# The last feed-forward tile quantised in three pieces, turned by DMA, with three down products in separate PSUM banks

## The edit

Only the last tile (31) is handled in another way; all other tiles keep theirs.

- Each chunk of its h is quantised by itself as soon as it is there: its own block scales, its own row unit (late_unit), its own rounding. GpSimd multiplies by the scales for the first two chunks, VectorE for the third.
- The high and low halves are written to h_h and h_l, and transposing DMAs, two for each chunk, bring them to hTh and hTl. The fp32 transposes on TensorE and the evictions from their PSUM banks are gone.
- Each chunk has its own down product, in one of the three PSUM banks that the transposes used, and its own scaled addition to the residual tile (three in place of one), since the row units differ.
- In VectorE's program the residual of tile 30 moves behind the quantising of the last piece. The store of tile 30 is issued behind the last transposes.
- In the attention part twelve semaphores of one helper job become five; the order of its instructions stays.

```diff
@@ -233,7 +233,8 @@
                              "w_step_done", "w_sum_done", "w_round_done", "w_q_done"))
         wT_ps, wT_hi, wT_lo = sem("wT_ps"), sem("wT_hi"), sem("wT_lo")
 
-        L = {n: sem("last_" + n) for n in ("amax", "scale", "inv", "x", "abs", "sum", "round", "out", "q", "ps", "hi", "lo")}
+        L = {n: sem("last_" + n) for n in ("steps", "abs", "ps", "hi", "lo")}
+        LAST_AMAX, LAST_SCALE, LAST_INV, LAST_OUT, LAST_X, LAST_SUM, LAST_ROUND, LAST_Q = range(1, 9)
 
         block = ctx.enter_context(nc.Block())
 
...
@@ -1059,6 +1062,14 @@
         def width(c):
             return CHUNKS[c][1] * P
 
+        def chunk_blocks(c):
+            return slice(cols(c).start // BLOCK, cols(c).stop // BLOCK)
+
+        LATE_SCALE, LATE_MAX, LATE_BLOCK_INV, LATE_EXP, LATE_X, LATE_UNIT, LATE_INV, LATE_NSCALE, LATE_FACTOR, LATE_SUM, LATE_NEG = range(1, 12)
+
+        def late_step(c, step):
+            return 11 * c + step
+
         @block.sync
         def _(sp):
             def by_chunk(ap):
@@ -1078,7 +1089,7 @@
                 sp.dma_start_transpose(by_chunk(hTl[:, a, :]), h_l[:]).then_inc(hT_in[a], 16)
 
             def store(t):
-                sp.wait_ge(S["out"], t + 1)
+                sp.wait_ge(S["out"], t + 1 if t < LAST else LAST + NC)
                 sp.dma_start(A["out"][bass.ds(t * P, P), :], tile(t)).then_inc(stored, 16)
 
             turn_z(1, 1)
@@ -1092,8 +1103,17 @@
                 if past(t, 2):
                     store(t - 2)
 
+            def turn_late(c):
+                sp.wait_ge(S["down"], LAST - 1)
+                sp.wait_ge(S["late_hi"], c + 1)
+                sp.dma_start_transpose(by_chunk(hTh[:, LAST % 2, cols(c)]), h_h[:, cols(c)]).then_inc(late_in[c], 16)
+                sp.wait_ge(S["late_lo"], c + 1)
+                sp.dma_start_transpose(by_chunk(hTl[:, LAST % 2, cols(c)]), h_l[:, cols(c)]).then_inc(late_in[c], 16)
+
             for t in range(TILES):
                 step(t, t % 2, t // 2)
+            for c in range(NC):
+                turn_late(c)
             store(LAST - 1)
             store(LAST)
             sp.wait_ge(stored, 16 * TILES)
@@ -1145,7 +1165,18 @@
                 h_quantise(t, 0)
                 h_quantise(t, 1)
 
-            over_tiles(pool, step, tail=2)
+            def late_quantise(c):
+                pool.wait_ge(S["late_steps"], late_step(c, LATE_NEG))
+                pool.wait_ge(S["h_lo"], 2 * LAST)
+                at = chunk_blocks(c)
+                nc.gpsimd.tensor_tensor(blocks(h_q[:, cols(c)]), blocks(h_neg[:, cols(c)]),
+                                        block_scalars(h_nscale[:, at], at.stop - at.start), ALU.mult).then_inc(S["late_q"], 1)
+
+            def last_step(t, a):
+                for c in range(NC - 1):
+                    late_quantise(c)
+
+            over_tiles(pool, step, last_step, tail=2)
 
         @block.scalar
         def _(act):
@@ -1192,10 +1223,14 @@
                     act.wait_ge(*landed)
                 nc.scalar.activation(h_h[:, halves[i]], h_q[:, halves[i]], ACT.Copy).then_inc(S["h_hi"], 1)
 
+            def late_magnitude(c):
+                act.wait_ge(S["late_steps"], late_step(c, LATE_X))
+                nc.scalar.activation(h_abs[:, cols(c)], h_x[:, cols(c)], ACT.Abs, scale=STEP).then_inc(S["late_abs"], 1)
+
             def late_high(c):
-                act.wait_ge(S["late_ps"], c + 1)
-                act.wait_ge(S["down"], LAST - 1)
-                nc.scalar.activation(hTh[:, LAST % 2, cols(c)], late_ps[c][:, 0:width(c)], ACT.Copy).then_inc(S["late_hi"], 1)
+                act.wait_ge(S["late_q"], c + 1)
+                act.wait_ge(hT_in[1 - LAST % 2], LANDED * PAIRS)
+                nc.scalar.activation(h_h[:, cols(c)], h_q[:, cols(c)], ACT.Copy).then_inc(S["late_hi"], 1)
 
             ln_sum(1, 1)
             ln_square(1, 1)
@@ -1228,9 +1263,20 @@
                 h_magnitude(t, 0)
                 h_magnitude(t, 1)
 
-            over_tiles(act, step, tail=2)
-            for c in range(NC):
-                late_high(c)
+            def last_step(t, a):
+                gate(t, a, 0)
+                h_high(t - 1, 0, (hT_in[a], LANDED * (PAIRS - 1)))
+                h_high(t - 1, 1, None)
+                gate(t, a, 1)
+                late_magnitude(0)
+                gate(t, a, 2)
+                late_high(0)
+                late_magnitude(1)
+                late_high(1)
+                late_magnitude(2)
+                late_high(2)
+
+            over_tiles(act, step, last_step, tail=2)
 
         @block.vector
         def _(dve):
@@ -1327,10 +1373,52 @@
                     dve.wait_ge(*landed)
                 nc.vector.tensor_tensor(h_l[:, halves[i]], h_q[:, halves[i]], h_h[:, halves[i]], ALU.subtract).then_inc(S["h_lo"], 1)
 
+            def late_scale(c):
+                at, unit = chunk_blocks(c), slice(c, c + 1)
+                n = at.stop - at.start
+                dve.wait_ge(S["h_amax"], NC * LAST + c + 1)
+                nc.vector.tensor_scalar(h_scale[:, at], h_amax[:, at], 1 / 6, 1e-12, ALU.mult, ALU.max).then_inc(S["late_steps"], 1)
+                nc.vector.tensor_reduce(late_max[:, unit], h_amax[:, at], AX.X, ALU.max).then_inc(S["late_steps"], 1)
+                dve.wait_ge(S["late_steps"], late_step(c, LATE_SCALE))
+                nc.vector.reciprocal(h_inv[:, at], h_scale[:, at]).then_inc(S["late_steps"], 1)
+                dve.wait_ge(S["late_steps"], late_step(c, LATE_MAX))
+                nc.vector.tensor_scalar(late_exp[:, unit].bitcast(I32), late_max[:, unit].bitcast(I32), EXPONENT, None,
+                                        ALU.bitwise_and).then_inc(S["late_steps"], 1)
+                dve.wait_ge(S["late_steps"], late_step(c, LATE_BLOCK_INV))
+                nc.vector.tensor_tensor(blocks(h_x[:, cols(c)]), blocks(h[:, cols(c)]), block_scalars(h_inv[:, at], n),
+                                        ALU.mult).then_inc(S["late_steps"], 1)
+                dve.wait_ge(S["late_steps"], late_step(c, LATE_EXP))
+                nc.vector.tensor_scalar(late_unit[:, unit], late_exp[:, unit], 2.0 ** -100, None, ALU.max).then_inc(S["late_steps"], 1)
+                dve.wait_ge(S["late_steps"], late_step(c, LATE_UNIT))
+                nc.vector.reciprocal(late_inv[:, unit], late_unit[:, unit]).then_inc(S["late_steps"], 1)
+                dve.wait_ge(S["late_steps"], late_step(c, LATE_INV))
+                nc.vector.tensor_scalar(h_nscale[:, at], h_scale[:, at], late_inv[:, unit], -H_SCALE, ALU.mult, ALU.mult).then_inc(S["late_steps"], 1)
+                nc.vector.tensor_scalar(late_factor[:, unit], late_unit[:, unit], K["gates"][:, 1:2], None, ALU.mult).then_inc(S["late_steps"], 1)
+
+            def late_round(c):
+                dve.wait_ge(S["late_abs"], c + 1)
+                nc.vector.scalar_tensor_tensor(out=h_x[:, cols(c)], in0=h_abs[:, cols(c)], scalar=STEP_MIN, in1=h_x[:, cols(c)],
+                                               op0=ALU.max, op1=ALU.add).then_inc(S["late_steps"], 1)
+                dve.wait_ge(S["late_steps"], late_step(c, LATE_SUM))
+                nc.vector.scalar_tensor_tensor(out=h_neg[:, cols(c)], in0=h_abs[:, cols(c)], scalar=STEP_MIN, in1=h_x[:, cols(c)],
+                                               op0=ALU.max, op1=ALU.subtract).then_inc(S["late_steps"], 1)
+
+            def late_quantise(c):
+                at = chunk_blocks(c)
+                dve.wait_ge(S["late_steps"], late_step(c, LATE_NEG))
+                nc.vector.tensor_tensor(blocks(h_q[:, cols(c)]), blocks(h_neg[:, cols(c)]),
+                                        block_scalars(h_nscale[:, at], at.stop - at.start), ALU.mult).then_inc(S["late_q"], 1)
+
             def late_low(c):
                 dve.wait_ge(S["late_hi"], c + 1)
-                nc.vector.tensor_tensor(hTl[:, LAST % 2, cols(c)], late_ps[c][:, 0:width(c)], hTh[:, LAST % 2, cols(c)],
-                                        ALU.subtract).then_inc(S["late_lo"], 1)
+                dve.wait_ge(hT_in[1 - LAST % 2], LANDED * PAIRS)
+                nc.vector.tensor_tensor(h_l[:, cols(c)], h_q[:, cols(c)], h_h[:, cols(c)], ALU.subtract).then_inc(S["late_lo"], 1)
+
+            def late_residual(c):
+                dve.wait_ge(S["late_down"], c + 1)
+                dve.wait_ge(S["out"], LAST + c)
+                nc.vector.scalar_tensor_tensor(out=tile(LAST), in0=late_ps[c][:], scalar=late_factor[:, c:c + 1], in1=tile(LAST),
+                                               op0=ALU.mult, op1=ALU.add).then_inc(S["out"], 1)
 
             def scale_out(t, a):
                 wait_past(dve, S["out"], t)
@@ -1379,11 +1467,31 @@
                 if past(t, 1):
                     residual(t - 1)
 
-            over_tiles(dve, step)
+            def last_step(t, a):
+                scale_out(t - 1, 1 - a)
+                hidden(t, a, 0)
+                h_block_max(t, 0)
+                h_low(t - 1, 0, (hT_in[a], LANDED * (PAIRS - 1)))
```

(77 more changed lines are left out.)

## The program it belongs to

```python
def fp4_quant_dequant(x):            # blocks of 16 along the last dim
    scale = max(jnp.max(jnp.abs(xb), axis=-1) / 6.0, 1e-12)
    return nearest_of_E2M1_grid(xb / scale) * scale

def fp4_linear(x, w):
    return jnp.einsum('bsk,nk->bsn', fp4_quant_dequant(x), fp4_quant_dequant(w))

x = x + tanh(g_xattn) * attention(layernorm(x), ctx_1024, mask)   # 4096 rows of 512, 77 keys
z = layernorm(x)
h = silu(fp4_linear(z, w_gate)) * fp4_linear(z, w_up)             # 1408 wide
out = x + tanh(g_ffn) * fp4_linear(h, w_down)
```

## Baseline

| | |
|---|---|
| time, median of 3 runs | 1119.19 us (1118.18 to 1120.01) |
| profiled execution: its own time | 1116.66 us |
| profiled execution: span | 1114.9 us |
| TensorE busy | 1058.9 us (95%) |
| VectorE busy | 912.5 us (82%) |
| ScalarE busy | 486.0 us (44%) |
| GpSimd busy | 452.7 us (41%) |
| mean granted TensorE clock | 0.992 of full speed |

### One profiled run, no edit

The page is one execution under the profiler, slowest core; times in us unless marked ns, Lnnn a source line. Parts: engine busy times, 40 slices in busy tenths (PEclk is TensorE's granted clock), DMA queues, the critical chain, the costliest instruction groups (busy, mean ns, idle before and its releaser), DMA issues.

```text
span 1114.9 us, 21810 instructions
## 1 busy us (share of the span) xinstructions
PE 1058.9 (95%) x7643; PEld 627.5 (56%) x7643; DVE 912.5 (82%) x1631; ACT 486.0 (44%) x836; POOL 452.7 (41%) x594
## 2 busy tenths in 40 slices
PE   3799999999999977999999999999999999999997
PEld 3677777777787743444444444444444444444443
DVE  6888888888888858788788788888878878888864
ACT  5466666565666644334334333333433433343211
POOL 4466676666767633232223223323222322332211
PEclk9999999999999998999999999999999999999999
DMA  6111111111111002222322322322232232232230
GB/s 206 40 58 38 56 38 56 38 58 38 56 38 56 11 1 42 49 55 50 69 61 45 71 64 45 69 64 46 55 65 59 45 71 64 45 71 64 46 60 31
DMA packets 141201, 60.96 MB, mean 55 GB/s; under 512 B 125275, under 2 KB 127579, under 8 KB 141173
## 3 DMA queue, kind: packets, MB, share of 16 engines
q1 hardware_dynamic: 140453, 60.50, 22.1%
q10 hardware_dynamic: 720, 0.09, 0.1%
HBM read 21.71 MB, written 8.39 MB: 27 GB/s over the span
## 4 chain that ended last, share of the span: by engine, by line
PE 59%; DVE 2%; ACT 1%; POOL 1%; issue 1%; DMA 0%; POOLq 0%; SPq 0%; DVEq 0%; ACTq 0%
PE down_ps L1430 20%; PE up_ps L1396 19%; PE gate_ps L1396 19%; DMA hTl<-h_l 0%; DVE h_neg L1297 0%; ACT squares L1158 0%; ACT z L1164 0%; DVE z_x L1253 0%; POOL h_q L1126 0%; DVE h_x L1285 0%; DVE h_x L1291 0%; ACT h_abs L1187 0%; POOL f_rstd L1113 0%; ACT h_h L1193 0%; ACT row L1154 0%
## 5 line engine op out<-in xcount | busy, mean ns | idle before, releaser
L1126 POOL TENSOR_TENSOR h_q<-h_neg,h_nscale 128x768 f32<-128x768 f32 x64 | 103.1, 1612 | 341.4 <-DVE h_neg L1297 341.4
L1396 PE MATMUL gate_ps<-Fh,zTh 128*128 128x512 f16 (+1 forms) x384 | 139.3, 363 | 3.5 <-ACT silu L1181 2.3
L1396 PE MATMUL up_ps<-Fh,zTh 128*128 128x512 f16 (+1 forms) x384 | 139.4, 363 | 2.2 <-DVE h L1274 2.2
L1430 PE MATMUL down_ps<-Fh,hTh 128*128 128x512 f16 x352 | 134.9, 383 | 4.9 <-DMA hTl<-h_l 4.1
L1396 PE MATMUL up_ps<-Fl,zTh 128*128 128x512 f16 (+1 forms) x384 | 139.4, 363 | 0.0
L1396 PE MATMUL up_ps<-Fh,zTl 128*128 128x512 f16 (+1 forms) x384 | 139.4, 363 | 0.0
L1396 PE MATMUL gate_ps<-Fh,zTl 128*128 128x512 f16 (+1 forms) x384 | 139.3, 363 | 0.0
L1396 PE MATMUL gate_ps<-Fl,zTh 128*128 128x512 f16 (+1 forms) x384 | 139.3, 363 | 0.0
L1274 DVE SCALAR_TENSOR_TENSOR h<-up_ps,silu 128x512 f32<-128x512 f32 (+1 forms) x96 | 62.1, 647 | 92.1 <-PE up_ps L1396 91.2
L1430 PE MATMUL down_ps<-Fl,hTh 128*128 128x512 f16 x352 | 134.8, 383 | 0.0
L1430 PE MATMUL down_ps<-Fh,hTl 128*128 128x512 f16 x352 | 134.5, 382 | 0.0
(11 more groups left out here) (194 smaller groups left out, 2691.9 us busy)
## 6 DMA issues: line engine op xcount, KB each, us to landing
w_raw<-in_units SPq DMA_DIRECT2D x33, 256.0 KB, 2.8
X<-in_x SPq DMA_DIRECT2D x32, 256.0 KB, 2.7
out_x<-X SPq DMA_DIRECT2D x32, 256.0 KB, 2.3
X<-in_Wk SPq DMA_DIRECT2D x2, 512.0 KB, 8.1
X<-in_Wq SPq DMA_DIRECT2D x2, 512.0 KB, 9.9
X<-in_Wv SPq DMA_DIRECT2D x1, 1024.0 KB, 10.7
X<-in_Wo SPq DMA_DIRECT2D x1, 1024.0 KB, 11.0
zTh<-z_h SPq DMA_TRANSPOSE x31, 2.4
```

Of the source, the lines that this page charges most:

```text
L1126: nc.gpsimd.tensor_tensor(blocks(h_q[:, halves[i]]), blocks(h_neg[:, halves[i]]), block_scalars(h_nscale[:, half_blocks[i]], half_blocks[i ...
L1396: last = nc.tensor.matmul(dst[:, 0:width(c)].rearrange("p (u n) -> p u n", n=P), x[:, a, at], w[:, units + first:units + first + count, k, :],
L1430: last = nc.tensor.matmul(down_ps[:], x[:, a, at], K[y][:, w], start=(i == 0 and n == 0), stop=(i == NT - 1 and n == 2))
```

## A guess before measuring

TensorE was taken as the limit up to the last gate and up product; the last down product's end moving from 1111.64 to about 1104.7 gave 6.9 us, taken as 6.6, so 1112.6 us, range 1111.0 to 1115.2.

## Timing with the edit

Run time went down by 0.66%.

| | before | after |
|---|---|---|
| median of 6 runs | 1118.32 us (1118.02 to 1120.01) | 1111.59 us (1109.56 to 1113.18) |
| profiled execution: its own time | 1116.66 us | 1112.26 us |
| profiled execution: span | 1114.9 us | 1110.4 us |
| the last tile's tail (below) | 36.29 us | 29.29 us |

The ratio of the times is 0.9934, 95% interval 0.9921 to 0.9948: 0.66% faster, which is 7.4 us of 1118.32 (5.8 to 8.8 by the interval); the medians differ by 6.7 us.

The account below looks back on a forecast made before the run.

Parts of the forecast that it names:

- The slow restart: Last down product before the change: 33 matmuls take 8.83 us instead of 7.1, starting slowly after TensorE's pause.
- VectorE's chain: Quantising the last h on VectorE: 5.3 us per 512-column chunk, six 0.69 us passes plus 1.2 us of short instructions.
- the three low halves: VectorE's last output for each piece of the last h, forecast at about 1091.6, 1096.5 and 1099.3 us.
- the pieces' transposes: Last tile's transposing DMAs: 2.5 us to landing, third queued about 0.6 us; pieces there at 1094, 1099 and 1102.4 us.
- The end of the last down product: Three down products from 1097.5 us, 2.6, 2.6 and 1.95 us, almost without a pause, ending about 1104.7 instead of 1111.64.
- Little slack: VectorE's chain in the last tile: each microsecond that it slips goes into the end.
- The step that was off: Gain at the kernel's end: 6.9 us summed, 6.6 taken, because VectorE's chain has little slack.
- The feared case: Last tile: longer VectorE chain, slower transposes, third piece after 1107 us, TensorE restarts slowly, about 1118 us; same 0.05.

## Review

### Why the prediction was right in its mechanism and a little short in its size

**Main cause.** The kernel became 0.66% faster (ratio 0.9934, 0.9921 to 0.9948) because TensorE no longer stands between the last two down products. Before, it had no down product to run for 5.3 us (1097.5 to 1102.81) while the last h was quantised, transposed and split, and then needed 8.83 us for 33 matmuls; after, the last three products start at once behind the one before and need 7.14 us. 5.3 + 1.7 = 7.0 us, and the tail from the last tile's first gate matmul to the last residual went from 36.29 to 29.29 us, 7.00 less.

**Which part of the change does it.** Quantising in three pieces, each with its own row unit and its own down product, is what moves the work beneath TensorE's products: with the pieces turned by fp32 transposes on TensorE as before, the tail was 31.32 us, 4.97 less than the kernel before. The transposing DMAs bring the other 2.03 us, and only because TensorE has tile 30's down product and the first two pieces' to run while they land; with the DMAs alone and h quantised whole, the tail grew to 41.74 us and the kernel was slower (ratio 1.0039, 1.0026 to 1.0053). The regrouped semaphores of the attention part show no effect: the last tile started at 1078.31 and 1078.82 us in two runs that kept the old ones, and at 1078.61, 1078.68 and 1078.89 in three with the new. (In the profiled execution of the kernel before it started at 1076.12, after a faster stretch early in the attention part.)

**The slow restart.** The forecast took the 8.83 us as 7.1 plus a slow start after the pause. With 13 unused matmuls put into the pause of the kernel before, the granted clock stayed at 1.00, the down product took 7.30 us and the tail lost 1.53 us. So of the 7.00 us about 1.5 are the clock (0.51 of full speed, the 1.2 GHz level, over 3.2 us, after 3.1 us without matmuls and 2.2 us with the transposes alone) and 5.5 the pause itself with the refilling behind it. The Trainium skill's page "TensorE: Matmul & The Clock Gate" (section "What's actually happening") says that the slow rate is the default and that activity lifts it; the trace agrees, as filling the pause was enough to keep the fast rate.

**VectorE's chain.** The forecast counted 5.3 us for a 512-column chunk on VectorE and put the three low halves at 1091.6, 1096.5 and 1099.3 us. From the second chunk's h to the third's (1090.14 to 1095.38) it took 5.24 us: 3.98 in the six wide passes, counted from start to start, and 1.26 in the short instructions, forecast at 4.1 and 1.2. Put on the time axis of the trace before (less 2.56 us, by which the last tile starts later in the trace after), the low halves ended at 1091.6, 1096.4 and 1099.2. The forecast assumed that the pieces' transposes land as fast as those of the layer's input z, 2.5 us; 2.4 were measured, with 0.7 us of queueing for the third, forecast 0.6. The end of the last down product, forecast at 1104.7, came at 1104.6 on that axis.

**Little slack.** The forecast said that each microsecond by which VectorE's chain slips goes into the end. With one residual moved ahead of the third piece, the chain slipped by 1.94 us and the tail grew by 1.76: nearly so, but the first 0.2 us are free.

**The step that was off.** The forecast summed 6.9 us and then said "I take 6.6, since VectorE's chain has little slack and each microsecond that it slips goes into the end". That deduction of 0.3 us was the mis-sized term: the chain did not slip against the count (it ended 0.1 us early), the tail lost 7.00 us, and the ratio makes the gain 7.4 us (5.8 to 8.8). For the same reason the range, 1111.0 to 1115.2 around 1112.6, lay on the wrong side: 2.6 us of room for slips, 1.6 for a larger gain or a faster level. The median of 1111.59 us is near its lower end, and the ratio on the 1118.32 us of the kernel before gives 1110.9, just below it and 1.7 us below the forecast. Of these 1.7 us, 0.8 are the gain (7.4 against 6.6) and 0.9 the level from which the sum began: 1119.19 us in three runs of the kernel before, where six gave 1118.32 and 18 further ones 1119.32; from 1119.19 the same ratio would give 1111.8. The 0.4 us between the ratio's 7.4 and the tail's 7.00 lie within the interval; no run shows a cause for them. The direction, the cause and the path to the end were as forecast.

**The feared case.** The strongest way to no gain was a third piece later than 1107 us with a pause and a slow restart. On the axis of the trace before it was there at 1102.3. Even with the chain 1.94 us late the pause was 1.58 us, the clock stayed at 1.00, and 5.2 of the 7.0 us remained.

What stays open: why the granted clock between 40 and 60 us, in the attention part, was 1.00 in the profiled execution of the kernel before, 0.75 in that of the kernel after and 0.76 to 0.83 in the other four; it was not tried, and the tails leave it out.

### What to carry to other kernels

The last tile of a pipelined loop has no next tile to hide its vector work under; cut that work into the chunks in which its input arrives, so that it lies under the products that produce the rest, and give each chunk an accumulation of its own when a scale differs. A slower but independent path (for a piece of 512 columns, a transposing DMA of 2.4 us against 0.45 us of TensorE transposes and 1.3 us of evictions) wins only where something covers its latency: ask first what runs meanwhile. Value a pause of TensorE at its length plus what the clock takes after it, and read the gain in the tail of the trace, not in spans that differ by their start.

### What the runs showed of the hardware

- In these runs a longer pause of TensorE cost more behind it. After 1.58 us the clock stayed at 1.00; after 3.1 us without matmuls and 2.2 us with transposes the next 8 matmuls ran at about half rate (0.51); after 9.4 us 13 did (0.50). The 33 matmuls of the last down product took 7.14 us without a pause, and 8.83 and 10.17 us behind the two longer ones. The Trainium skill's page "TensorE: Matmul & The Clock Gate" (section "Wait — 56ns, not 53.3ns?") states start-to-start times of 426.7 ns cold and 215.7 ns warm at 512 columns; the trace agrees, with 12 fast matmuls of that width in 2.59 us, 0.216 each, and, in the run with the DMAs alone, slow ones starting at 1109.99, 1110.41 and 1110.84 us.
- GpSimd and VectorE hold each other up or not, depending on what VectorE runs beside GpSimd's multiplication. In the timeline of after, VectorE rounds the last 640 columns of tile 30 in two steps, each with two operands in SBUF, and GpSimd's multiplication of the first 768 lies beside both. The first step took 0.81 us, the second 2.00. The multiplication took 2.01 us, against 1.28 for the 640 columns behind it, whose pace would make about 1.5 (an estimate from the 1.28): both engines lost time. Beside the last tile's pieces VectorE ran h from PSUM, and neither lost any:

```profile
1077.56 0.81 DVE L1337 SCALAR_TENSOR_TENSOR h_x<-h_abs,h_x 128x640 f32<-128x640 f32 x1
1078.41 2.00 DVE L1343 SCALAR_TENSOR_TENSOR h_neg<-h_abs,h_x 128x640 f32<-128x640 f32 x1
...
1090.14 0.68 DVE L1320 SCALAR_TENSOR_TENSOR h<-up_ps,silu 128x512 f32<-128x512 f32 x1
```

```profile
1077.72 2.01 POOL L1146 TENSOR_TENSOR h_q<-h_neg,h_nscale 128x768 f32<-128x768 f32 x1 [17.30 <-DVE h_neg L1343]
1080.49 1.28 POOL L1146 TENSOR_TENSOR h_q<-h_neg,h_nscale 128x640 f32<-128x640 f32 x1 [0.76 <-DVE h_neg L1343]
1090.30 1.06 POOL L1172 TENSOR_TENSOR h_q<-h_neg,h_nscale 128x512 f32<-128x512 f32 x1 [8.54 <-DVE h_neg L1403]
```

  The Trainium skill's page "GPSIMD Engine Reference" (section "1. Specifications") says that GpSimd shares its SBUF interfaces with VectorE and contends with VectorE instructions that have two SBUF inputs; the trace agrees: time was lost beside two SBUF inputs (2.00 against 0.81 us on VectorE), and none beside h, which has one input in PSUM (0.68 us).
